# Graph passes of a GNN kernel: rounded part and exact remainder of the table side by side, one 512-column product per count block

## The chip, the cores and the metric

The kernel runs on one core of a Trainium2 chip. The metric is the device time of one execution in microseconds, from start to end on that core. Engines are named as the profile does: PE is TensorE's matmul side, PEld its weight loads, DVE is VectorE, ACT is ScalarE, POOL is GpSimd and SP is SyncE, which here only starts transfers. TensorE's granted clock has two levels, 1.2 and 2.4 GHz; the profile gives it as a share of 2.4 GHz.

## The reference

6250 nodes carry rows of 256 floats; 106250 edges (src, dst), sorted by dst, join them. Four layers follow one another: a hypergraph convolution, a recurrent layer, graph attention and a mixture of experts. The change touches only the first:

```python
def _hypergraph_conv(x, hei, W, b, num_nodes, num_edges):
    xw = x @ W.T
    deg_n = segment_sum(ones, src); deg_e = segment_sum(ones, he)
    edge_feat = (1/deg_e)[:, None] * segment_sum(xw[src], he)
    out = (1/deg_n)[:, None] * segment_sum(edge_feat[he], src)
    return out + b
x = x + prelu(conv2(prelu(conv1(layernorm(x)))) + layernorm(x))
```

Each convolution is two passes over the edges: a pass sums, for every node, the table rows of its neighbours, and divides by the node's degree. Two convolutions make four passes.

## The kernel before, in words

`stage_row_pass` is one pass; it is called four times (s1 "edge", s2 "mid", s3 "edge", s4 "last"). The 6272 padded nodes are 49 blocks of 128. A pass makes its sums in 78 items, in the order that `order_of_items` gives.

24 of them are windows ("D"): the sums of one block of 128 nodes by a dense product. For each window the matrix `counted` in DRAM holds how often each node is a neighbour, as 49 blocks of 128x128 counts. SP loads them in seven chunks of seven blocks (448 KB) into `ring`, which has four slots. The table of the pass lies in SBUF in two parts: `high_half` is the table rounded to the short format in which TensorE takes a product in one pass, `low_half` is what the rounding left. For each count block PE does two products into the same PSUM bank: counts by `low_half` (258 columns, two of them ones, which gives the degree in column 256) and counts by `high_half` (256 columns). That is 98 products with 98 weight loads in a window; the four passes have 4704 count blocks.

54 items are groups ("G") of eight tiles of 128 edges. POOL gathers the rows of the neighbours from DRAM (eight indirect transfers in a group, ring `rows` of three groups), DVE makes the one-hot matrices (`one_group`), and PE multiplies in full precision; a column of ones gives the degree. In s2, s3 and s4 the order is three groups, then 24 times a window and two groups, then three groups. In s1 `counted` does not exist yet: ACT blanks it, DVE finds the places (`make_keys`, `compare`, `make_places`), POOL scatters the counts in four batches after its 44th group, and each batch releases some windows. Items: 44 groups, 17 windows, seven times a group and a window, three groups.

After each item ACT copies the sum out of PSUM into `raw` (line 608; four banks and four `raw` in turn). DVE divides by the degree and does the rest of the node's work (`finish`, lines 655 to 700). In s1 and s2 the result is turned by PE (`turn`), multiplied by the weights (`make`) and stored by ACT. In s4 `finish` also adds the node's own rows (`at_node`, two loads of 128 KB for each item), normalises, for which ACT takes a square root (line 611) that DVE waits for, and the turned rows go to `xt_d`.

What starts the transfers sets the order. SP's queue holds the chunk loads. In s4 it also holds, for each item, two loads of `at_node` (line 464) behind a wait for the item's `x1_ready`, and a store of turned rows (line 472) behind a wait for the store before it (line 471); a chunk load behind them waits with them. ACT's queue holds the stores of results (line 579). For a group the row where a transfer starts is read from SBUF into registers, eight at a time (line 426); each queue and each purpose (`starts_of`) has its own set.

Of the kernel before, what the change touches and what calls it, by code (L numbers as in the profile page):

```python
# [11 lines left out]
F32 = mybir.dt.float32  # L12
# [6 lines left out]
P = 128  # L19
N = 6250  # L20
D = 256
# [299 lines left out]
def stage_row_pass(nc, cst, name, kind, table, to, low, high, acc, degrees=None, w_from=None, bias_from=None, own=None,  # L321
# [15 lines left out]
    lag = 3 if makes else 1  # L337
# [6 lines left out]
    with ExitStack() as ctx:  # L344
# [5 lines left out]
        raw = [room.take(W) for _ in range(4)]  # L350
# [7 lines left out]
        low_half, high_half = low[:].bitcast(F32R), high[:].bitcast(F32R)  # L358
# [5 lines left out]
        if makes:  # L364
# [5 lines left out]
            y = [room.take(D) for _ in range(2)]  # L370
# [16 lines left out]
        if builds:  # L387
# [5 lines left out]
            again_i = room.take(QS * QT).bitcast(I32).rearrange("p (q c) -> p q c", q=QS)  # L393
        last, mid = kind == "last", kind == "mid"
# [14 lines left out]
        deg_out, keyed, placed = sems("deg_out keyed placed", builds)  # L409
        zero_in = sems("zero_in0 zero_in1 zero_in2 zero_in3", builds)  # L410
# [5 lines left out]

        def chunk(n):
            return ring[:, n % CR, :]

# [27 lines left out]
        def _(sp):  # L447
            start = starts_of(mybir.EngineType.SP)

            def load_chunk(n):  # L450
# [4 lines left out]
                if n >= CR and (n - CR) % NG == NG - 1:  # L455
                    sp.wait_ge(group_done, at_d[(n - CR) // NG] + 1)
                elif n >= CR:
                    sp.wait_ge(a_used, (NG - 1) * ((n - CR) // NG) + (n - CR) % NG + 1)
                sp.dma_start(chunk(n), counted[win, :, c * BG * P:(c + 1) * BG * P]).then_inc(a_in[n % CR], 16)

            def load_node(i):
                first = start(i)
                for c in range(2):
                    sp.dma_start(at_node[i % 2][:, c, :], own[c][bass.ds(first, P), :]).then_inc(node_in[i % 2], 16)

            turned_at = starts_of(mybir.EngineType.SP)

            def store_turned(k):
                sp.wait_ge(turned_out, k + 1)
                if k:  # L470
                    sp.wait_ge(xt_stored, 16 * k)
                sp.dma_start(xt_d[:, :, bass.ds(turned_at(k), P)], xt[k % 2]
                             ).then_inc(xt_stored, 16)
# [5 lines left out]
            if kind == "last":  # L479
                for i in range(2):  # L480
                    load_node(i)
# [3 lines left out]
            for g in range(NG):  # L485
                sp.dma_start(low[:, g * BG:(g + 1) * BG, 0:D], blocks_of(table[0:NP_, :])[g]).then_inc(x_in[g], 16)
# [2455 lines left out]
```

## Time and profile before

| | us |
|---|---|
| median of three runs | 5651.27 (5649.14 to 5653.26) |
| the profiled execution | 5648.31 |
| its span | 5646.6 |
| busy in the span: PE, PEld, DVE, ACT, POOL | 4207.9, 3636.0, 2446.8, 952.5, 3341.4 |
| s1, from the end of the opening | 60 to 1256 |
| s2 | 1256 to 1886 |
| s3 | 1886 to 2466 |
| s4 | 2466 to 3160 |
| the other layers | 3160 to 5646 |

The span is the profiled part of the execution; 1.7 us of the execution lie outside it. Busy time of PE is the union of its matmul records, which overlap, so it tells when PE had work and not how fast it went. A full-precision product leaves two matmul records, a product in the short format one. The stages were set apart by the first and last instructions of each pass.

### The profile page before, as it was taken

Reading aid. Unit: us, or ns where it says so; the run is one execution under the profiler, and the core shown is the slowest. Engines: PE = TensorE matmul, PEld = TensorE weight load, DVE = VectorE, ACT = ScalarE, POOL = GpSimd, SP = SyncE. Lnnn points to the kernel's source line nnn. Section 1 sums busy time; section 2 is a strip of 40 time slices with the busy share of each in tenths; the row PEclk is TensorE's granted clock in tenths of the full one; section 3 lists DMA queues with packets and bytes.
Section 4 is the critical chain, followed back from the end, with each engine's and each line's share of the span. In section 5 each row is a group of like instructions: output and inputs, shape, how many; then the busy total and the mean of one; then the engine's idle time right before and its main releaser. Section 6 shows DMA issues by size and latency. Waiting matters only on the chain. (4 is left out here: it accounts for less than half of the span.)

```text
span 5646.6 us, 79810 instructions
## 1 busy us (share of the span) xinstructions
PE 4207.9 (75%) x24806; PEld 3636.0 (64%) x24806; DVE 2446.8 (43%) x6654; ACT 952.5 (17%) x2714; POOL 3341.4 (59%) x3423
## 2 busy tenths in 40 slices
PE   2666156588999699968888699996376667775598
PEld 1444156577999689957878599984254444444487
DVE  7731000013333322235555322236587777776444
ACT  1011000011111100011111243334111111113243
POOL 4776777736666677766656211113677777772555
PEclk8787578798999899989999799998687777777799
DMA  7887145467777688868888308102655555553355
GB/s 275 261 266 257 46 132 156 157 211 255 255 254 252 204 277 280 282 217 270 277 258 280 126 0 241 44 4 80 185 141 142 142 142 142 142 138 129 95 93 88
DMA packets 523932, 1015.66 MB, mean 180 GB/s; under 512 B 92040, under 2 KB 342351, under 8 KB 520055
## 3 DMA queue, kind: packets, MB, share of 16 engines
q1 hardware_dynamic: 312915, 516.25, 27.9%
q0 software_dynamic: 158784, 367.72, 23.7%
q10 hardware_dynamic: 51908, 127.88, 6.6%
q8 instruction: 140, 2.29, 0.2%
q14 instruction: 185, 1.52, 0.1%
HBM read 851.40 MB, written 237.46 MB: 193 GB/s over the span
## 5 line engine op out<-in xcount | busy, mean ns | idle before, releaser
L511 POOL DMA_INDIRECT acc<-table,ids x1296 | 1266.9, 978 | 583.4 <-issue 381.1
L951 PE MATMUL s_part<-low_half,s_ring 128*128 128x258 f32 x4704 | 1193.4, 294 | 339.8 <-DMA s_ring<-counted 339.5
L953 PE MATMUL s_part<-high_half,s_ring 128*128 128x256 f32 x4704 | 1162.6, 287 | 0.0
L951 PEld LDWEIGHTS s_part<-low_half,s_ring 128*128 128x128 f32 x4704 | 917.0, 195 | 355.7 <-issue 239.5
L934 PE MATMUL s_part<-acc 128*128 128x257 f32 x3456 | 882.6, 405 | 244.1 <-DMA acc<-xn_d,ids 182.6
L1831 POOL DMA_INDIRECT at_rows<-h_t,ids x832 | 814.3, 979 | 260.9 <-issue 249.3
L953 PEld LDWEIGHTS s_part<-high_half,s_ring 128*128 128x128 f32 x4704 | 915.8, 195 | 2.1
L934 PEld LDWEIGHTS s_part<-acc 128*128 128x128 f32 x3456 | 683.1, 204 | 354.5 <-DMA acc<-xn_d,ids 189.8
L655 DVE TENSOR_SCALAR s_inv<-acc 128x1 f32<-128x1 f32 x312 | 47.5, 152 | 1891.6 <-ACT acc L608 1880.3
L2236 PE MATMUL at_part<-at_rows,at_onehot 128*128 128x264 f32 x1664 | 575.9, 473 | 4.4 <-DVE at_onehot L2053 4.4
L511 POOL DMA_INDIRECT acc<-xn_d,ids x432 | 428.0, 991 | 206.0 <-issue 126.9
L520 POOL DMA_INDIRECT counted<-acc,s_place x416 | 407.8, 980 | 126.8 <-issue 126.8
L1429 POOL COPY acc<-h 128x125 f32 x160 | 66.7, 417 | 574.5 <-DVE h L1457 574.5
L2236 PEld LDWEIGHTS at_part<-at_rows,at_onehot 128*128 128x128 f32 x1664 | 350.6, 232 | 65.0 <-issue 12.0
L608 ACT ACTIVATE acc<-s_part 128x257 f32<-128x257 f32 x312 | 119.5, 383 | 1041.1 <-PE s_part L953 734.4
L2662 POOL DMA_INDIRECT out<-ex_y,ex_ids x112 | 178.8, 1596 | 165.4 <-DMA out<-ex_y,ex_ids 116.9
L707 DVE TENSOR_TENSOR acc<-s_fixed,rel 128x1024 f32<-128x1024 f32 x216 | 263.9, 1222 | 9.0 <-DVE s_x L660 2.9
L2046 DVE TENSOR_TENSOR at_rows<-at_rows,at_ps_w 128x1024 f32<-128x1024 f32 x208 | 250.7, 1205 | 38.6 <-issue 38.0
L898 PE MATMUL s_psY<-acc 128*128 128x256 f32 x624 | 176.9, 409 | 79.5 <-ACT acc L566 79.5
L1374 PE MATMUL sw_ps<-xs,wih 128*128 x1600 | 189.5, 277 | 1.2 <-PEq L1330 1.2
L898 PEld LDWEIGHTS s_psY<-acc 128*128 128x128 f32 x624 | 123.5, 206 | 102.7 <-ACT acc L560 85.5
L921 PE MATMUL s_part<-acc 128*128 128x257 f32 x432 | 132.7, 389 | 74.0 <-DVE acc L710 48.3
(407 smaller groups left out, 5942.5 us busy)
## 6 DMA issues: line engine op xcount, KB each, us to landing
s_ring<-counted SPq DMA_DIRECT2D x672, 448.0 KB, 5.3
counted<-in_x ACTq DMA_DIRECT2D x24, 3136.0 KB, 15.1
xs_d<-blank SPq DMA_DIRECT2D x38, 1032.0 KB, 12.4
table<-acc ACTq DMA_DIRECT2D x195, 128.0 KB, 2.5
acc<-table,ids POOLq DMA_INDIRECT x1299, 4.5
low_half<-table SPq DMA_DIRECT2D x21, 896.0 KB, 15.1
ex_x<-xs_d SPq DMA_DIRECT2D x60, 258.0 KB, 3.3
at_rows<-h_t,ids POOLq DMA_INDIRECT x832
```

Source lines behind the costliest of these rows:

```text
L511: pool.indirect_dma_start(rows[:, j % R, k, 0:D], None, table[0:NP_, :], bass.IndirectOffsetOnAxis(cst["ids"][:, t:t + 1], 0)).then_inc(ro ...
L520: pool.indirect_dma_start(cst["counted_flat"], bass.IndirectOffsetOnAxis(place[:, q, k:k + 1], 0), times[:, q, k:k + 1], None, bounds_chec ...
L707: dve.tensor_tensor(onehot[:, j % OG], iota.unsqueeze(1).to_broadcast([P, JT, P]), cst["rel"][:, 1, JT * g:JT * g + JT].unsqueeze(2).to_br ...
L898: ins = pe.matmul(psY[:, 0:D], turned_x[k % 2][:, h, :], w[:, h, :], start=(h == 0), stop=(h == 1))
L934: ins = pe.matmul(part[i % 4][:, 0:D + 1], onehot[:, k % OG, t, :], rows[:, k % R, t, 0:D + 1], start=False, stop=(t == JT - 1))
L951: pe.matmul(part[i % 4][:, 0:D + 2], counts_of, low_half[:, c * BG + b, 0:D + 2], start=(c == 0 and b == 0), stop=False)
L953: ins = pe.matmul(part[i % 4][:, 0:D], counts_of, high_half[:, c * BG + b], start=False, stop=(c == NG - 1 and b == BG - 1))
L1374: pe.matmul(ps[u][half][:, q * C:(q + 1) * C], wih[:, kk, col:col + P], xs[:, kk, bass.ds(step, 1), :].rearrange("p a c -> p (a c)"), star ...
L1831: pool.indirect_dma_start(rows[:, t % AHEAD, :], None, table, bass.IndirectOffsetOnAxis(cst["ids"][:, t:t + 1], 0)).then_inc(rows_in[t % A ...
L2046: dve.tensor_tensor(rv[:, :, 0:D].rearrange("p t (h d) -> p t h d", h=H8), rv[:, :, 0:D].rearrange("p t (h d) -> p t h d", h=H8), ps_w[:, ...
L2236: ins = pe.matmul(part[k][:, 0:W], onehot[:, t, :], row, start=(t % JT == 0), stop=False)
L2662: pool.indirect_dma_start(out, bass.IndirectOffsetOnAxis(ids[u][:, c:c + 1], 0), y[u][:, c, :], None, compute_op=ALU.add).then_inc(added[u ...
```

## The change

The two parts of the table become one tile, `both_halves`, with the remainder in columns 0 to 255 of each block and the rounded part in 256 to 511. PE does one product of 512 columns for each count block into a whole PSUM bank. ACT copies 512 columns of a window's sum, and DVE adds the two halves in `finish`. The ones columns are gone. The degrees come otherwise: in s1 DVE sums the seven count blocks of each chunk and then the seven sums (`sum_chunks`), PE multiplies the total by a column of ones in `make` two items later, ACT copies it along with the made row, and DVE finishes an item one item later than before; a chunk's slot is free only when PE and DVE have both read it. In s2 the inverse degrees of all blocks are computed once (`inv_of`), and s2 to s4 read them for windows. In s4 the loads of `at_node` and the stores of turned rows go from SP's queue to ACT's, and SP's queue holds chunk loads alone.

```diff
-                pe.matmul(part[i % 4][:, 0:D + 2], counts_of, low_half[:, c * BG + b, 0:D + 2],
-                          start=(c == 0 and b == 0), stop=False)
-                ins = pe.matmul(part[i % 4][:, 0:D], counts_of, high_half[:, c * BG + b], start=False,
+                ins = pe.matmul(part[i % 4][:], chunk(n)[:, b * P:(b + 1) * P].bitcast(F32R),
+                                both[:, c * BG + b].bitcast(F32R), start=(c == 0 and b == 0),
                                 stop=(c == NG - 1 and b == BG - 1))
...
+            def sum_chunks(k):
+                for c in range(NG):
+                    n = NG * k + c
+                    dve.wait_ge(a_in[n % CR], 16 * (n // CR + 1))
...
+                    dve.tensor_reduce(sums[:, c, :], chunk(n).rearrange("p (b n) -> p n b", n=P), AX.X, ALU.add
+                                      ).then_inc(a_summed, 1)
...
+                dve.tensor_reduce(total_sum, sums.rearrange("p c n -> p n c"), AX.X, ALU.add).then_inc(column_ready, 2)
...
+                pe.matmul(psY[:, D:D + 1], total_sum, cst["ones"][:, 0:1], start=True, stop=True).then_inc(column_out, 1)
...
+                    if halves:
+                        link(dve.tensor_tensor(raw[u][:, 0:D], raw[u][:, 0:D], raw[u][:, D:2 * D], ALU.add))
+                    if halves and not builds:
+                        by = cst["inv_of"][:, items[i][1]:items[i][1] + 1]
...
-                if kind == "last":
-                    sp.wait_ge(x1_ready, i + 1)
-                if kind == "last" and i + 2 < NI:
-                    load_node(i + 2)
-                if kind == "last" and i >= 2:
-                    store_turned(i - 2)
...
+                if kind == "last" and 1 <= i < NI - 1:
+                    load_node(i + 1)
+                if kind == "last" and 3 <= i < NI + 3:
+                    store_turned(i - 3)
...
-                    act.activation(raw[i % 4][:, 0:D + 1], part[i % 4][:, 0:D + 1], ACT.Copy).then_inc(raw_ready, 1)
+                    width = D + 1 if items[i][0] == "G" else 2 * D
+                    act.activation(raw[i % 4][:, 0:width], part[i % 4][:, 0:width], ACT.Copy).then_inc(raw_ready, 1)
```

In ACT's loop the two new steps stand between the store of the item before and the copy of turned rows.

## Rows read from the trace of the kernel before

**Rows 1.** Stretches: us; PE, PEld, DVE, ACT, POOL busy; PEclk, DMA share, GB/s.

```profile
1100.00:1245.00 145.00, 145.00 (x993) 129.80 (x992) 20.01 (x64) 19.33 (x68) 63.00 (x67) 1.00 0.67 219
...
1327.00:1850.00 523.00, 522.78 (x3496) 489.74 (x3495) 171.64 (x437) 72.08 (x207) 356.49 (x368) 1.00 0.76 251
...
1955.00:2428.00 473.00, 457.27 (x3088) 427.64 (x3087) 101.98 (x299) 26.78 (x70) 354.73 (x375) 1.00 0.83 279
...
2537.00:3120.00 583.00, 500.96 (x3221) 470.78 (x3220) 318.56 (x920) 62.16 (x207) 353.27 (x368) 0.92 0.85 272
```

**Rows 2.** Timeline of ScalarE: sum-bank copies of windows; start, duration, what, idle.

```profile
1327.31 0.39 ACT L608 ACTIVATE acc<-s_part 128x257 f32<-128x257 f32 x1 [6.01 <-PE s_part L953]
...
1850.65 0.39 ACT L608 ACTIVATE acc<-s_part 128x257 f32<-128x257 f32 x1 [6.01 <-PE s_part L953]
...
1955.47 0.39 ACT L608 ACTIVATE acc<-s_part 128x257 f32<-128x257 f32 x1 [12.68 <-PE s_part L953]
...
2427.90 0.39 ACT L608 ACTIVATE acc<-s_part 128x257 f32<-128x257 f32 x1 [12.87 <-PE s_part L953]
...
2537.45 0.39 ACT L608 ACTIVATE acc<-s_part 128x257 f32<-128x257 f32 x1 [5.67 <-PE s_part L953]
...
3120.64 0.39 ACT L608 ACTIVATE acc<-s_part 128x257 f32<-128x257 f32 x1 [3.47 <-PE s_part L953]
```

**Rows 3.** Waits (us, times, longest): one of the second pass, two of the fourth.

```profile
POOL acc L511 <- PE s_part L921: 66.0, 25, 3.9
...
PE s_part L951 <- DMA s_ring<-counted: 84.3, 25, 7.1
...
POOL acc L511 <- PE s_part L921: 128.3, 24, 9.7
```

**Rows 4.** Waits of SyncE, fourth pass.

```profile
SPq L464 <- DVE s_x L687: 67.3, 25, 18.5
```

**Rows 5.** Timeline of TensorE: 33 starts apart, 13 starts apart, then eight and four records.

```profile
1337.20 0.28 PE L953 MATMUL s_part<-high_half,s_ring 128*128 128x256 f32 x1
...
1341.13 0.28 PE L951 MATMUL s_part<-low_half,s_ring 128*128 128x258 f32 x1
...
2602.67 0.41 PE L953 MATMUL s_part<-high_half,s_ring 128*128 128x256 f32 x1
...
2605.45 0.41 PE L951 MATMUL s_part<-low_half,s_ring 128*128 128x258 f32 x1
...
1400.24 1.90 PE L934 MATMUL s_part<-acc 128*128 128x257 f32 x8
...
1401.97 1.03 PE L898 MATMUL s_psY<-acc 128*128 128x256 f32 x4
```

**Rows 6.** Timeline of GpSimd, one gather of a run of eight.

```profile
1088.26 0.95 POOL L511 DMA_INDIRECT acc<-xn_d,ids  x1 [0.30 <-issue]
```

**Rows 7.** Fourth pass: ScalarE timeline, a register load, then issues of SyncE.

```profile
2772.70 0.38 ACT L608 ACTIVATE acc<-s_part 128x257 f32<-128x257 f32 x1
...
2776.82 0.20 ACT L611 ACTIVATE acc<-acc 128x1 f32<-128x1 f32 x1 [3.74 <-DVEq L692]
...
2778.02 0.38 ACT L608 ACTIVATE acc<-s_part 128x257 f32<-128x257 f32 x1
...
2602.61 0.20 ACT L611 ACTIVATE acc<-acc 128x1 f32<-128x1 f32 x1 [4.49 <-DVEq L692]
...
2606.39 0.34 ACTq L579 DMA_DIRECT2D x_d<-acc  x1
...
L464 SPq DMA_DIRECT2D acc<-xn_d x78: 347/384/1537, 2471.0 to 3142.2; - x78
...
L472 SPq DMA_DIRECT2D xt_d<-acc x78: 541/565/1268, 2542.7 to 3166.0; - x78
...
DMA to landing us min/median/max: 2.2/3.9/6.9
```

**Rows 8.** One line's instructions: the nearest reduction; ns min/median/max, then starts.

```profile
L1911 DVE TENSOR_REDUCE at_lows<-at_onehot x2: 1208/1214/1219, 4017.4 to 4018.6; 104x8 f32<-104x1024 f32 x2
```

More of the change, by code:

```diff
@@ L318, in skip_to, with stage_row_pass @@
         self.at = at
-def stage_row_pass(nc, cst, name, kind, table, to, low, high, acc, degrees=None, w_from=None, bias_from=None, own=None,
+def stage_row_pass(nc, cst, name, kind, table, to, both, acc, degrees=None, w_from=None, bias_from=None, own=None,
                    builds=False, xt_d=None):
@@ L357, in stage_row_pass @@
         iota = fixed[:, 0:P]
-        low_half, high_half = low[:].bitcast(F32R), high[:].bitcast(F32R)
+        low, high = both[:, :, 0:D], both[:, :, D:2 * D]
         if bias_from is not None:
@@ L369, in stage_row_pass @@
             psY = m.ps(f"{name}_psY", [P, 512])
-            y = [room.take(D) for _ in range(2)]
+            y = [room.take(D + 1) for _ in range(2)]
         if counts:
@@ L454, in load_chunk @@
                         sp.wait_ge(scattered[q], 16 * QT)
[L455 to L458, printed above, removed]
+                if n >= CR:
+                    sp.wait_ge(a_used, n - CR + 1)
+                if builds and n >= CR:
+                    sp.wait_ge(a_summed, n - CR + 1)
                 sp.dma_start(chunk(n), counted[win, :, c * BG * P:(c + 1) * BG * P]).then_inc(a_in[n % CR], 16)
[L461 to L473, printed above, removed]
             if makes:
@@ L587, in blank @@
                 act.dma_start(counted[win], cst["no_edges"]).then_inc(zero_in[q], 16)
+            if kind == "last":
+                for i in range(2):
+                    load_node(i)
             for g in range(NG):
                 act.wait_ge(x_in[g], 16)
-                act.activation(high_half[:, g * BG:(g + 1) * BG], low[:, g * BG:(g + 1) * BG, 0:D], ACT.Copy
+                act.activation(high[:, g * BG:(g + 1) * BG].bitcast(F32R), low[:, g * BG:(g + 1) * BG], ACT.Copy
                                ).then_inc(halved, 1)
@@ L813, in tiles_alone @@
                     dve.wait_ge(moved, n + 1)
+                for bank in (0, 2, 3) if parked else range(4):
+                    dve.memset(part[bank][:], 0.0).then_inc(moved, 1)
                 dve.memset(acc[:], 0.0).then_inc(alone_added, 1)
@@ L886, in turn @@
                 if counts:
-                    pe.matmul(psT[b][0:1, D:D + P], raw[k % 4][:, D:D + 1], cst["ident"][:], start=True, stop=True)
+                    at = 2 * D if narrow and items[k][0] == "D" else D
+                    pe.matmul(psT[b][0:1, D:D + P], raw[k % 4][:, at:at + 1], cst["ident"][:], start=True, stop=True)
                 frm = x[b] if makes else row[b]
```

168 lines of the change are left out of this document (103 added, 65 removed).

## Prediction

> **What bounds the kernel now.** I read the stretches first, since the four passes, which are all that the change touches, may have different limits. Four stretches of the trace without the passes' openings stand in [rows 1]: the end of s1 (1100 to 1245), then the windows of s2, s3 and s4. The reader is to see that PE is busy all of the time in s1's end (145.00 of 145.00 us) and in s2 (522.78 of 523.00), nearly all in s3 (457.27 of 473), and least in s4 (500.96 of 583), where the granted clock falls to 0.92 and the DMA engines are busiest (0.85).
>
> Then the pace. The copies of the first and the last window's sum are 23 windows apart [rows 2], each window with two groups: (1850.65 - 1327.31) / 23 = 22.75 us in s2, (2427.90 - 1955.47) / 23 = 20.54 in s3, (3120.64 - 2537.45) / 23 = 25.36 in s4. A floor for this comes from POOL: a gather takes 0.95 us and the gap before it 0.30 [rows 6], and two groups are 16 gathers: 20.0 us. So s3 runs at POOL's pace, s2 2.75 us above it at PE's, and POOL waits for PE there, 66.0 us in total [rows 3].
>
> s4 is at nobody's pace. PE waits for chunks, 84.3 us in 25 stalls, and POOL waits for PE, 128.3 us [rows 3]. The chunks are late because SP's queue holds them behind the loads of the node's own rows, which wait for DVE, 67.3 us for one of the two x tiles alone [rows 4].
>
> **Part 1, one product for two.** At the high clock 33 starts of the old products take 1341.13 - 1337.20 = 3.93 us, 0.1191 each, and a block of two 0.2382. At the low clock 13 starts take 2.78 us, 0.2138 each [rows 5]. That is 256 columns at 1.2 GHz (0.2133): one column per cycle. At 2.4 GHz the columns would take 0.1067, so 0.0124 of each start are not columns, and the new form pays such a thing once for 512. No old product of this format is so wide. The ends: 0.2133 for a block (columns alone) and 0.2382 (the extra grows with the columns). The nearest row is the full-precision record, whose length is that of 512 cycles: eight take 1.90 us and four 1.03, so one takes 0.2175 [rows 5]. I take 0.217. It saves 0.021 a block, 49 x 0.021 = 1.04 us a window, with both ends between 0 and 1.22. At the low clock it saves nothing.
>
> The Trainium skill ("TensorE: Matmul & The Clock Gate", "Wait — 56ns, not 53.3ns?") gives 215.7 ns between starts at 512 columns and 2.4 GHz, and some 62 ns of sequencer time for a matmul when the hardware decoder is off; by that page the window would save 1.1 us, and two instructions (weights and product) of 62 ns would explain the 0.1191. The trace agrees with the second as far as it goes.
>
> s2 is at PE's pace, so all of it counts: 24 x 1.04 = 25 us. The new pace, 21.7, stays above POOL's 20.0, and only chunks that come late could take some back. s3 has POOL's floor: at most 24 x (20.54 - 20.02) = 12 us, at least 0; PE's wait for gathers and chunks shrinks only in part, and I take 6.
>
> **Part 2, degrees in s1.** DVE gets seven reductions of 896 elements a window. The nearest row reduces 1024 in 1.214 us [rows 8], so 1.06 each, 7.4 us and 1.1 for the total. It reads the counts with a stride, which that row does not; twice as long would be 17. PE needs 49 x 0.217 + 1.3 for turning and making, 12 us, a window. Up to 12 DVE is hidden; at 17 it would hold the chunk slots, and each of the seven windows of s1's end would grow by 4 or 5 us. The 17 windows ahead of them wait for scatters on POOL, whatever PE does. One item's delay of `finish` costs nothing while `turn` comes half an item later still. PE's added column product is bound by one full-precision record, 0.2 us. So s1's end, where PE is the pace: 7 x (1.04 - 0.2) = 6 us saved; ends -8 and +30.
>
> **Part 3, the wider copy and the added halves.** ACT's copy of 512 columns costs between nothing and another 0.38 us over [rows 7]; I take 0.2, and DVE's addition about what the two dropped degree instructions gave back. In s1, s2 and s3 both lie beside PE. In s4 they count 0.3 a window.
>
> **Part 4, the queues of s4.** This is the largest term. SP's queue is free, so PE's 84.3 us of chunk waits and the low clock after them should mostly go. PE's own pace would be s3's 20.5 less 1.0, plus 0.6 for two transposes an item: 20. But ACT now issues three more transfers an item, in order with the copies that DVE waits for. The loop ACT-DVE-ACT in [rows 7]: from the copy of the sum to the square root 2776.82 - 2772.70 = 4.12 us, from there to the next copy 1.20. Into that second stretch go two loads (0.36 each, by 0.384 and the shorter one of in_x) and a store (0.565), with gaps of 0.1: 1.6 us. So 6.9 an item, 20.8 for three, 21.1 with part 3. The register loads come on top: the store after a square root starts 3.78 us later where one lies between, against 0.2 without [rows 7], so 3.6 us for eight groups, and there are now three sets on ACT: 2 / 8 x 3 x 3.6 = 2.7 us a window. Sum: 23.8 us a window, against 25.36. That ACT becomes the pace is what is late next. The ends: 21.6, if the register loads hide and only the DMA engines count (0.85 x 25.36 [rows 1]), and 27, if chunks and ACT delay each other. Saved: 24 x 1.56 = 37 us.
>
> DMA traffic is the same. The Trainium skill ("DMA: Bandwidth & Descriptors", "Issuing engines are not separate DMA queues") says that transfers started by different engines run on the same 16 DMA engines and interleave. By that page s4 gains no bandwidth by the move, only the order, and the floor of 21.6 stands.
>
> **Sum.** 6 + 25 + 6 + 37 = 74 us off the profiled execution's 5648.31 (span 5646.6 and 1.7 around it): 5574. The median of the runs lies 3 us above that execution, so 5577. The stages after 3160 are untouched.
>
> **Rivals.**
> - The free SP queue decides s4, and ACT's added issues hide in its waits: 21.6 us a window, 24 x 3.76 = 90 off in s4, 127 in all: 5524. For it: ACT is idle some 4 us of each item. Against it: DVE waits for ACT in just that loop.
> - s4 gains nothing: ACT's queue gives back all that SP's gave, 25.4 a window. 37 off in all: 5614. For it: the sum above leaves only 1.56 us of 25.
> - The wide product costs two narrow ones, 0.238 a block: PE saves nothing, s1's end pays 1.5 us; only s4's 37 stay: 5615. Against it: the low-clock rows show one column per cycle.
> - Slower than before: ACT stands still at its store of turned rows until the store before it has landed (median 3.9, longest 6.9 us [rows 7]). As long as a landing takes less than the loop's 6.9 us it costs nothing. With the landings at 10 us, because chunks now come without pause on engines already busy 0.85, the item takes 10 and the window 30: 24 x 4.6 = 110 more in s4, 37 less elsewhere: 5724. It decides from 27.4 us a window on, a mean landing of 9 us.
> - The change does not do what it says, since s1 takes its other program or chunks are held by DVE from the first window: no change, 5651.
>
> **How the numbers follow.** The forecast, with s4 between 22.8 and 24.8 a window, 5553 to 5601: 0.50. Free queue 5524: 0.16. Nothing in s4: 0.16. Wide product at the old price: 0.08. Slower: 0.06. No change: 0.04. Faster by over 0.2% (11 us, about what a measurement of this kernel can tell) holds for the first four: 0.90; within it 0.04; slower 0.06. The range must reach both the free queue's case and the two near 5615, with a few us for their own spread: 5520 to 5630; it leaves out about a tenth to a fifth.
>
> **What would show it.** Starts of the 512-column products 0.216 to 0.218 apart where PEclk is 1.0 (0.238 refutes part 1). The pace of s2 at 21.7 (22.7: the gain is lost to chunks or ACT). The pace of s3 between 20.0 and 20.5, with POOL hardly waiting for PE. In s4 PE's wait for chunks well under 84 us, the items of ACT 6.9 apart, and gaps of 3.6 us by register loads on its queue; a pace of 23.8. DVE's reductions near 1.06 us. The prediction is wrong most easily in s4: if PE waits there for turned rows or free banks more than it waited for chunks, ACT has taken SP's place.

## The result and the profile after

| | before | after |
|---|---|---|
| median of ten runs, us | 5650.2 (5642.7 to 5658.0) | 5629.4 (5624.6 to 5637.5) |
| ratio | | 0.9965, 95% interval 0.9955 to 0.9974 |
| the profiled execution, us (span) | 5648.31 (5646.6) | 5628.76 (5627.0) |

The kernel is 21 us faster. The prediction had 74 less, 5577 us; the time after, 5629.4, lies just inside the upper end of its range of 5520 to 5630. In the tables below a stage ends with ScalarE's last copy of a sum. The "opening" is the time from there to the copy of the first window's sum, the pace is that of 23 windows with two groups each.

| | s1 ends | s2: length, opening, pace | s3 | s4 |
|---|---|---|---|---|
| before | 1244.3 | 641.1, 83.1, 22.75 | 575.1, 70.1, 20.54 | 695.7, 77.0, 25.36 |
| after | 1252.3 | 626.9, 78.8, 22.31 | 571.3, 71.3, 20.11 | 686.4, 70.3, 25.20 |
| predicted change | -6 | -25 | -6 | -37 |
| measured change | +8.0 | -14.2 | -3.8 | -9.3 |

What comes behind s4 took 2490.3 us before and 2490.2 after. So the four stages hold all of the result, and each fell short of its term (each stage is read from one trace of either kernel). The stretches of after that answer to [rows 1] are these (us; PE, PEld, DVE, ACT, POOL busy; PEclk, DMA share, GB/s), first the end of s1, then s2, s3 and s4:

```profile
1103.00:1253.00 150.00, 145.20 (x655) 111.51 (x653) 118.12 (x138) 20.16 (x65) 61.60 (x65) 1.00 0.64 210
1320.00:1845.00 525.00, 523.85 (x2424) 442.70 (x2423) 175.52 (x417) 78.24 (x210) 372.52 (x378) 1.00 0.77 256
1945.00:2415.00 470.00, 455.90 (x1987) 370.78 (x1987) 106.75 (x279) 32.10 (x70) 355.72 (x376) 1.00 0.83 284
2515.00:3095.00 580.00, 493.28 (x2105) 394.86 (x2106) 324.76 (x896) 64.74 (x207) 361.64 (x376) 0.95 0.83 276
```

PE issues a third fewer instructions in s2 (2424 for 3496) and is still busy all of the time: busy time is the union of records and does not tell that products became cheaper. In s1's end PE, busy without a break before, now has 5 us of gaps and DVE went from 20.01 to 118.12 us. In s4 the clock rose only from 0.92 to 0.95 and the DMA share did not rise.

The windows' copies on ScalarE, for [rows 2] (start, duration, what, idle before):

```profile
1331.10 0.60 ACT L608 ACTIVATE acc<-s_part 128x512 f32<-128x512 f32 x1 [5.75 <-PE s_part L998]
...
1844.19 0.60 ACT L608 ACTIVATE acc<-s_part 128x512 f32<-128x512 f32 x1 [5.77 <-PE s_part L998]
...
2520.74 0.59 ACT L608 ACTIVATE acc<-s_part 128x512 f32<-128x512 f32 x1
...
3100.36 0.60 ACT L608 ACTIVATE acc<-s_part 128x512 f32<-128x512 f32 x1
```

(1844.19 - 1331.10) / 23 = 22.31 in s2 and (3100.36 - 2520.74) / 23 = 25.20 in s4. In s2 the copy waits for the product, as before. In s4 it waits for nothing that the profile names: the sum was long ready when ACT came to it.

The price of a product, for [rows 5]: the timeline of PE from four instants on gives the rest of one run of 28 products each time (start, duration, what, count):

```profile
1347.66 5.68 PE L998 MATMUL s_part<-both_halves,s_ring 128*128 128x512 f32 x24
...
1348.82 4.52 PE L998 MATMUL s_part<-both_halves,s_ring 128*128 128x512 f32 x19
...
1351.78 1.56 PE L998 MATMUL s_part<-both_halves,s_ring 128*128 128x512 f32 x6
...
1352.71 0.63 PE L998 MATMUL s_part<-both_halves,s_ring 128*128 128x512 f32 x2
```

From 24 left to 2 left, 22 starts take 1352.71 - 1347.66 = 5.05 us, 0.2295 each with the chunk boundaries in it; the 13 from 1348.82 to 1351.78 take 0.2277 each. The median start of s2 is 0.2275 behind the one before it. Forecast: 0.216 to 0.218.

DVE in s1, timeline of one window. The degree's reductions are the new work (the answer to [rows 8]):

```profile
879.14 1.74 DVE L807 TENSOR_REDUCE acc<-acc 128x128 f32<-128x896 f32 x1
880.80 0.41 DVE L663 TENSOR_TENSOR acc<-acc 128x256 f32<-128x256 f32 x1
...
881.82 0.36 DVE L678 TENSOR_SCALAR acc<-acc,s_inv 128x256 f32<-128x256 f32 x1
882.41 11.60 DVE L802 TENSOR_REDUCE acc<-s_ring 128x128 f32<-128x896 f32 x7 [0.23 <-DVE acc L678]
894.10 1.74 DVE L807 TENSOR_REDUCE acc<-acc 128x128 f32<-128x896 f32 x1
```

One takes 1.7 us, not 1.06, and DVE has no gap: from one total to the next 894.10 - 879.14 = 14.96 us, which is the pace of the windows there. Before, they were 13.2 apart.

The waits of the fourth pass, for [rows 3] (us, times, longest):

```profile
POOL acc L491 <- PE s_part L969: 113.4, 26, 7.8
...
ACT acc L540 <- issue: 89.5, 23, 6.3
ACT acc L540 <- DMA x_d<-s_x: 73.9, 24, 6.0
...
ACT acc L540 <- DMA x_d<-acc: 59.5, 15, 6.2
PE s_psT L929 <- DVE acc L715: 57.4, 24, 5.3
...
PE s_part L998 <- DMA s_ring<-counted: 28.0, 30, 1.9
```

PE's wait for chunks fell from 84.3 to 28.0, as forecast. In its place PE waits 57.4 us for the rows that it is to turn, and POOL still waits 113.4 for PE. The new rows are ACT's: the copy of turned rows (L540) comes behind the landing of a transfer (73.9 and 59.5 us) or behind what the profile calls issue (89.5). The timeline of ACT shows what happens there, the answer to [rows 7]:

```profile
2573.05 0.36 ACTq L560 DMA_DIRECT2D x_d<-acc  x1
2577.36 0.34 ACTq L569 DMA_DIRECT2D acc<-in_x  x1
...
2738.88 0.56 ACTq L575 DMA_DIRECT2D xt_d<-acc  x1
2739.54 0.39 ACT L540 ACTIVATE acc<-s_psT 128x256 f32<-128x256 f32 x1 [2.44 <-PE s_psT L929]
2739.82 0.38 ACT L608 ACTIVATE acc<-s_part 128x257 f32<-128x257 f32 x1
2743.95 0.20 ACT L611 ACTIVATE acc<-acc 128x1 f32<-128x1 f32 x1 [3.75 <-DVEq L710]
2744.14 0.36 ACTq L560 DMA_DIRECT2D x_d<-acc  x1
2744.65 0.36 ACTq L569 DMA_DIRECT2D acc<-in_x  x1
2745.10 0.45 ACTq L569 DMA_DIRECT2D acc<-xn_d  x1
2748.03 0.56 ACTq L575 DMA_DIRECT2D xt_d<-acc  x1
2748.70 0.38 ACT L540 ACTIVATE acc<-s_psT 128x256 f32<-128x256 f32 x1 [4.55 <-DMA x_d<-acc]
2748.98 0.59 ACT L608 ACTIVATE acc<-s_part 128x512 f32<-128x512 f32 x1
```

The first two rows are a register load: 4 us between two issues. The others are one item: copy to copy 2748.98 - 2739.82 = 9.16 us instead of 6.9. Between the second load (done at 2745.55) and the store of turned rows at 2748.03 ACT stands still for 2.5 us, because the store before it, issued at 2738.88, landed only at 2747.98, 9.1 us later. 15 items of the pass have such a gap, 27 us in all. The row of that copy names a landing in `x_d`, which came last, though the queue stood at its wait for `xt_d`; so the names in the rows of L540 do not tell which transfer held ACT.

### The profile page after: what moved, and what is told of

The parts are those of the page before. It is cut to its first block and busy times, and to the rows that moved or that the text cites. A ratio compares the mean times of both kernels' runs of the same rounds, so it can differ in the third digit from the quotient of the medians.

```text
span 5627.0 us, 70908 instructions
## 1 busy us (share of the span) xinstructions
PE 4162.7 (74%) x20150; PEld 3353.7 (60%) x20150; DVE 2790.1 (50%) x6820; ACT 970.9 (17%) x2714; POOL 3359.6 (60%) x3423
## 5 line engine op out<-in xcount | busy, mean ns | idle before, releaser
L998 PE MATMUL s_part<-both_halves,s_ring 128*128 128x512 f32 x4704 | 1169.9, 403 | 288.9 <-DMA s_ring<-counted 287.6
L998 PEld LDWEIGHTS s_part<-both_halves,s_ring 128*128 128x128 f32 x4704 | 879.0, 191 | 521.8 <-issue 233.2
L982 PE MATMUL s_part<-acc 128*128 128x257 f32 x3456 | 890.1, 407 | 255.2 <-DMA acc<-xn_d,ids 192.3
L2281 PE MATMUL at_part<-at_rows,at_onehot 128*128 128x264 f32 x1664 | 562.1, 463 | 4.0 <-DVE at_onehot L2098 4.0
L802 DVE TENSOR_REDUCE acc<-s_ring 128x128 f32<-128x896 f32 x168 | 280.4, 1730 | 239.6 <-DMA s_ring<-counted 234.4
L663 DVE TENSOR_TENSOR acc<-acc 128x256 f32<-128x256 f32 x96 | 40.7, 424 | 675.0 <-ACT acc L608 675.0
L608 ACT ACTIVATE acc<-s_part 128x257 f32<-128x257 f32 (+1 forms) x312 | 139.7, 448 | 918.2 <-PE s_part L998 598.2
L1419 PEld LDWEIGHTS sw_ps<-xs,wih 128*128 128x128 f32 x1600 | 185.1, 194 | 1.5 <-issue 1.5
L540 ACT ACTIVATE acc<-s_psT 128x256 f32<-128x256 f32 x234 | 87.6, 374 | 563.1 <-PE s_psT L929 309.3
```

Source lines behind the costliest of these rows:

```text
L802: dve.tensor_reduce(sums[:, c, :], chunk(n).rearrange("p (b n) -> p n b", n=P), AX.X, ALU.add).then_inc(a_summed, 1)
L982: ins = pe.matmul(part[i % 4][:, 0:D + 1], onehot[:, k % OG, t, :], rows[:, k % R, t, 0:D + 1], start=False, stop=(t == JT - 1))
L998: ins = pe.matmul(part[i % 4][:], chunk(n)[:, b * P:(b + 1) * P].bitcast(F32R), both[:, c * BG + b].bitcast(F32R), start=(c == 0 and b == ...
L1419: pe.matmul(ps[u][half][:, q * C:(q + 1) * C], wih[:, kk, col:col + P], xs[:, kk, bass.ds(step, 1), :].rearrange("p a c -> p (a c)"), star ...
L2281: ins = pe.matmul(part[k][:, 0:W], onehot[:, t, :], row, start=(t % JT == 0), stop=False)
```

## The experiments

Unless it is said otherwise an experiment is the changed kernel with one edit; its stages are compared with those of after. e2 to e5 were executed once each. How well a stage repeats is seen from s3, which lay between 570.1 and 575.5 in all experiments but e4 (595.9), which has one more transfer in its opening, though the product and the distance of the blocks differ among them. s2 in the form of after lay between 626.9 and 629.5 in seven traces. s1 repeats less well: its end lay between 1252.3 and 1266.3 in six traces of one and the same program (e1 1263.7, e11 1266.3), and most of the difference is there before the first window. So s1 is read below from the sum of its 45th group, the first behind the 17 windows, to its last sum.

Batches of runs were made on different chips, and the kernel before took between 5648.8 and 5661.9 us beside them. A whole time is therefore best read as a ratio to the kernel before of the same batch, and a difference between stages of two batches can hold some of that spread.

**e1: queues of s4 put back.** The loads of node rows and the stores of turned rows return to SP's queue, in their old order.

```diff
+                if kind == "last":
+                    sp.wait_ge(x1_ready, i + 1)
+                if kind == "last" and i + 2 < NI:
+                    load_node(i + 2)
+                if kind == "last" and i >= 2:
+                    store_turned(i - 2)
...
-                if kind == "last" and 1 <= i < NI - 1:
-                    load_node(i + 1)
-                if kind == "last" and 3 <= i < NI + 3:
-                    store_turned(i - 3)
```

> The changed kernel with one part undone: in the fourth pass the loads of the node's own rows and the stores of turned rows stand in SyncE's queue again, as before the change. Theory A (the move only exchanged stalls: PE no longer waits for chunks, but ScalarE now waits for the landing of the stores and for three register sets): the fourth pass's pace is within 0.5 us of the changed kernel's 25.20 a window, and the whole within 12 us of 5629. Rival B (the move gained much and the wide product lost it in that pass): pace 26.5 or more, the whole 30 us longer. Rival C (the move cost): pace below 24, the whole 20 us or more shorter.

s4 710.1, pace 26.19: in this trace 24 us more than after, and 14 more than before. PE waits 100.0 us for chunks, against 84.3 before. The whole times say less. The median is 5653.0, ratio 0.998 (0.9967 to 0.9993), where the change has 0.9965: putting the queues back costs about 8 us of the whole, not 24, and the two intervals overlap. The trace is that of the longest of the twelve executions (5665.9), and no trace of the kernel before was taken in this batch. So the move is worth something between 8 and 24 us beside the wide product. That the wide product costs s4 14 us where the queues are the old ones is not shown: e1 is 11 us below the kernel before by its ratio, and s1 with 8 more, s2 with 14 less and s3 with 4 less, as in after, already make 10.

**e7: s1 makes two products again.** The ones columns return; for them the blocks of the table lie 514 elements apart, in all four passes, and the two parts of a block 258, so that the one product of s2 to s4 reads its 512 columns as two pieces.

```diff
-                both = gm.sb("both_halves", [P, NB, 2 * D])
+                both = gm.sb("both_halves", [P, NB * (2 * D + 2) + 2])
...
+                                if builds:
+                                    pe.matmul(part[i % 4][:, 0:D + 2], counts_of, both[:, c * BG + b, 0:D + 2].bitcast(F32R),
+                                              start=at_first, stop=False)
+                                    ins = pe.matmul(part[i % 4][:, 0:D], counts_of, high[:, c * BG + b].bitcast(F32R),
+                                                    start=False, stop=at_last)
+                                else:
+                                    ins = pe.matmul(part[i % 4][:].rearrange("p (h c) -> p h c", h=2), counts_of,
+                                                    sides[c * BG + b].bitcast(F32R), start=at_first, stop=at_last)
```

> The changed kernel with the first pass in the old form: two products a block, degree from two columns of ones, no sums on VectorE; passes two to four as changed. Theory A (VectorE's strided sums hold the chunk slots in the first pass): its windows run at 13.2 us again where they ran at 14 to 15, the pass ends 8 us earlier, the whole is 6 to 10 us below the changed kernel's 5629. Rival (the loss of 8 us there has another cause, such as the longer copy or the later stages): no difference beyond 3 us.

5643.1 us, ratio 0.9959 (0.9942 to 0.9976), which the change's 0.9965 can't be told from; 6 to 10 us less were expected. s1 ends at 1244.2, where it ended before, and takes 141.8 us from its 45th group's sum on: the +8 is s1's new program. But s2, where there was still one product of 512 columns, went back to 640.1, as if nothing had been gained there. That was expected by no theory; e12, e13 and e15 take it up.

**e2: the reduction reads in line.**

```diff
-                        dve.tensor_reduce(sums[:, c, :], chunk(n).rearrange("p (b n) -> p n b", n=P), AX.X, ALU.add
+                        dve.tensor_reduce(sums[:, c, :], chunk(n).rearrange("p (n b) -> p n b", n=P), AX.X, ALU.add
```

> The changed kernel with the seven sums of a chunk taken over neighbouring elements instead of elements 128 apart; the degrees of the first pass's windows are then other numbers, the work is the same in size. Theory A (the stride costs): a reduction of 896 takes about 1.0 us instead of 1.73, and the first pass's windows run at 12.5 to 13.2 us. Rival (the reduction costs that by itself, stride or not): 1.7 us and windows of 15 us as before.

The groups of DVE (count, then busy us and mean ns), after first:

```profile
L802 DVE TENSOR_REDUCE acc<-s_ring 128x128 f32<-128x896 f32 x168 | 280.4, 1730 | 239.6 <-DMA s_ring<-counted 234.4 <-DVE s_x L678 3.7 <-DVE acc L678 1.4
```

```profile
L802 DVE TENSOR_REDUCE acc<-s_ring 128x128 f32<-128x896 f32 x168 | 178.7, 1084 | 311.6 <-DMA s_ring<-counted 304.9 <-DVE s_x L678 3.7 <-DVE acc L678 1.4
```

1084 ns in line (the forecast's 1.06), 1730 strided. The windows of s1 that follow one another come 13.2 apart again, and its end, from the sum of its 45th group to its last sum, takes 141.3 us (before 141.4, after 148.4). So the stride is s1's loss. Five more traces with the strided sums have 146.6 to 150.0 there, and five more without sums 141.4 to 141.8; so the sums cost this stretch 5 to 9 us. The 17 earlier windows wait for scatters and lost almost nothing: the 45th group's sum comes at 1103.9, before at 1102.9. But without the loss there is no gain either: the 7 x 0.52 = 3.6 us that cheaper products should bring to the seven last windows don't show.

**e3: narrower products.** One product of 384, 192 or 128 columns for each block in s2, s3 and s4.

```diff
+        narrow_to = {"s1": 2 * D, "s2": 384, "s3": 192, "s4": 128}[name]
...
+                                cols = 2 * D if (c == 0 and b == 0) else narrow_to
```

> The changed kernel with products of 384 columns in the second pass, 192 in the third and 128 in the fourth, except the first of each window, which stays 512; the other columns' sums are left out. Starts apart at the high clock: by theory A (a fixed 0.012 to 0.014 us goes with every product of this format) 0.173, 0.093 and 0.067 us. By rival B (weights and product together never start faster than 0.119, and wide ones pay columns alone) 0.160 to 0.163, 0.119 and 0.119. By rival C (fixed part and a floor both) 0.173, 0.119 and 0.119.

PE's timeline, a window's first three chunks. After has one row for 512 columns; e3 has 384 and 128 (the row is named by its first product, which is 512 wide), and then 14 products of 128 columns at 2.4 GHz and 14 at 1.2:

```profile
1340.68 5.13 PE L998 MATMUL s_part<-both_halves,s_ring 128*128 128x512 f32 x21
```

```profile
1340.07 4.07 PE L1000 MATMUL s_part<-both_halves,s_ring 128*128 128x512 f32 x21
...
2733.10 2.76 PE L1000 MATMUL s_part<-both_halves,s_ring 128*128 128x512 f32 x21
...
2632.83 1.76 PE L1000 MATMUL s_part<-both_halves,s_ring 128*128 128x128 f32 x14
2635.77 3.36 PE L1000 MATMUL s_part<-both_halves,s_ring 128*128 128x128 f32 x14 [1.17 <-DMA s_ring<-counted]
```

From 512 to 384 columns 20 products save 5.13 - 4.07 = 1.06 us, 0.053 each: 128 columns at 2.4 GHz are 0.0533. At these widths the columns cost one cycle each; what is left of 0.2275 is 0.014, for 384 (median 0.174) also 0.014, and for the 256 of before 0.0124. It is paid once a product and does not shrink with width. From 384 to 128 columns 1.31 us are saved, 0.066 each, where 256 columns would be 0.107: the medians are 0.112 at 192 and 0.110 to 0.114 at 128, a floor near 0.11. The old products of 256 stood just above it. At the low clock 128 columns start every 0.213 us (median of 411 starts), as the 256 of before do, and 512 columns every 0.427 (after and e13). In s4 the cheapest products of all gave 706.0 instead of 686.4, though they are cheaper than the wide ones at either clock; so PE's product price is not what limits s4. The granted clock of s4 fell with them, to 0.77 between 2510 and 3110, where after has 0.95; what that cost was not measured.

**e4: no store of turned rows in s4.**

```diff
-                act.dma_start(xt_d[:, :, bass.ds(turned_at(k), P)], xt[k % 2]).then_inc(xt_stored, 16)
+                act.sem_inc(xt_stored, 16)
```

> The changed kernel without the stores of turned rows in the fourth pass (and their register sets and waits); the scratch they fill is filled once in the second pass from the input instead, so that later layers compute on other numbers and the second pass is longer. Theory A (ScalarE's queue, one thing after another, is the fourth pass's pace): it loses 3 x 0.65 us of issue, one register set (0.9) and the landing waits (27.2 us in 23 windows, 1.2) a window: 25.2 to 21.2, or to 22 if the DMA engines or GpSimd hold it. Rival B (TensorE or the chunks set the pace): 24.5 or more. Rival C (the landing waits alone count, the issues hide): 24.0.

s4 631.5, pace 23.14. The store and its register load are worth 2.06 us a window. The pace did not reach the 21 to 22 of theory A, and is below the 24.0 and 24.5 of the others.

**e5: one register set.** ACT's three purposes share one set of row starts, which now also keeps the eight groups behind, so that it loads eight of them 7 times and not 21.

```diff
-            stored_at, node_at, turned_at = (starts_of(mybir.EngineType.Activation) for _ in range(3))
+            stored_at = node_at = turned_at = starts_of(mybir.EngineType.Activation)
```

> The changed kernel, ScalarE's queue keeping one set of row starts for its three purposes in the fourth pass, so 7 register loads of eight instead of 21. Theory A: 14 loads of 3.6 us less on the queue that is the pace, 50 us less in the pass, so 23.2 us a window instead of 25.2. Rival B (they hide beside waits for TensorE and the DMA engines): 24.8 or more.

s4 645.6, 41 us less; pace 23.63. 14 loads of 3.6 us are 50, so most of each showed. An item without a stall takes 6.8 us here, copy to copy (2537.45 - 2530.65 in its timeline), as the forecast had it.

**e6: the degrees by two-input additions.** DVE halves the counts by additions instead of the strided reduction; with e5's edit.

```diff
-                        dve.tensor_reduce(sums[:, c, :], chunk(n).rearrange("p (b n) -> p n b", n=P), AX.X, ALU.add
-                                          ).then_inc(a_summed, 1)
+                        dve.tensor_tensor(sums[:, c, 0:3 * P], chunk(n)[:, 0:3 * P], chunk(n)[:, 3 * P:6 * P], ALU.add)
...
+                    tree_step(dve.tensor_tensor(sums[:, 0:3], sums[:, 0:3], sums[:, 3:6], ALU.add))
```

> The changed kernel with the one register set of the run before, and in the first pass the seven sums of a chunk replaced by one addition of 384 neighbouring elements, one copy of 128, and a tree of six additions for each window (same result). Theory A: both limits go, the first pass ends at 1245 instead of 1252 to 1255, the fourth is 40 to 50 us shorter: the whole 5575 to 5590 on a chip where the changed kernel takes 5629, a ratio to before of 0.987 to 0.990. Rival (each hides behind another limit): 0.995 or more.

5617.8 us, ratio 0.9939 (0.9926 to 0.9953). s4 as in e5 (646.4), but s1 ended at 1276.2, 24 us late. The stretch of the scatters took 555 us instead of 533, and the scatters themselves 430 us instead of 408. DVE and POOL in e6's timeline:

```profile
739.12 0.98 POOL L502 DMA_INDIRECT counted<-acc,s_place  x1 [0.30 <-issue]
...
740.35 1.76 DVE L816 TENSOR_TENSOR acc<-acc 128x1536 f32<-128x1536 f32 x1
740.40 2.56 POOL L502 DMA_INDIRECT counted<-acc,s_place  x1 [0.30 <-issue]
742.14 2.14 DVE L818 TENSOR_TENSOR acc<-acc 128x512 f32<-128x512 f32 x3
743.27 1.15 POOL L502 DMA_INDIRECT counted<-acc,s_place  x1 [0.30 <-issue]
```

A scatter is issued 0.05 us after an addition of 1.76 us began and takes 2.56 instead of 0.98. All 57 of e6's 416 scatters that took over 1.05 us overlap such an addition; in after, with reductions in their place, two did. This fits the Trainium skill ("SBUF — State Buffer", "SBUF: two separate sides"): a DVE instruction with two inputs in SBUF and a GpSimd instruction that reads SBUF exclude each other, and the later one waits for the whole of the earlier.

**e10: the kernel before with the queues of s4 moved, and nothing else.** (Against the kernel before.)

```diff
-                if kind == "last":
-                    sp.wait_ge(x1_ready, i + 1)
-                if kind == "last" and i + 2 < NI:
-                    load_node(i + 2)
-                if kind == "last" and i >= 2:
-                    store_turned(i - 2)
...
+                if kind == "last" and 1 <= i < NI - 1:
+                    load_node(i + 1)
+                if kind == "last" and 3 <= i < NI + 3:
+                    store_turned(i - 3)
```

> The kernel before with one part of the change alone: in the fourth pass the loads of the node's own rows and the stores of turned rows stand in ScalarE's queue. Theory A (that queue is the pace, and the pass hardly sees the product): the same pace as in the changed kernel less the wider copy and the addition, 24.8 to 25.3 a window, the whole 5 to 15 us below before. Rival B (the wide product gained its 0.5 us a window there too): 25.6 or more, the whole equal to before.

5631.1 us, ratio 0.9964 (0.995 to 0.9978): all of the change's gain. s4 679.0, 16.7 less than before, and 7.4 less than after.

**e13: the wide product alone**, in s2, s3 and s4, with the queues of before and s1 of before; blocks 514 apart, the rounded part in the first 256 columns. So its product is not quite that of the change. (Against the kernel before.)

```diff
+        split = builds
...
+                                else:
+                                    ins = pe.matmul(part[i % 4][:], counts_of, both[:, c * BG + b, 0:2 * D].bitcast(F32R),
+                                                    start=at_first, stop=at_last)
```

> The wide product by itself: passes two to four with one 512-column product a block, the wider copy, the added halves and the stored inverse degrees; the first pass in two products with ones columns behind each block, and the fourth pass's transfers on SyncE's queue as before the change. Theory A (the wide product saves 0.5 us a window where TensorE is the pace, and the copy and addition cost as much in the fourth pass): second pass 627 to 629 us long instead of 641, third within 4 of 571 to 575, fourth 5 to 15 longer than 696; the whole within 10 us of before, ratio 0.998 to 1.001. Rival B (the fourth pass gains too): ratio 0.995 or less. Rival C (the old s4 length of 710 us in the run with the queues back was a slow chip, not the product): fourth pass 690 to 700.

5655.3 us, ratio 0.9992 (0.998 to 1.0004): no change. s2 640.5 (before 641.1) and s4 711.3 (before 695.7). The 15.6 more in s4 come from traces of two batches and are not borne out by the whole: with the other stages as they are they would make it 11 us longer, and the interval ends at 2. So the wide product at this distance is worth nothing, in s2 for certain, and its price in s4 under the old queues stays open.

**e11: the store of turned rows ahead of the node loads**, with e5's edit.

```diff
-                if kind == "last" and 1 <= i < NI - 1:
-                    load_node(i + 1)
                 if kind == "last" and 3 <= i < NI + 3:
                     store_turned(i - 3)
+                if kind == "last" and 1 <= i < NI - 1:
+                    load_node(i + 1)
```

> The changed kernel with one register set on ScalarE's queue, and the store of turned rows issued before the two node loads of its item instead of behind them. With one register set alone the wait for the store before it was 41.8 us between the first and the last window's sum, in 20 waits. Theory A (the store lands late since it queues behind two loads of 128 KB): the waits fall under 15 us and the fourth pass runs at 22.3 to 22.8 us a window instead of 23.63. Rival B (it lands late since the DMA engines are full): the waits stay, 23.4 or more, since the order only moves them.

s4 638.3, pace 23.33, 7 us less than e5; in all 0.989 (0.9869 to 0.9911). The pace is nearer to rival B's 23.4 than to theory A's 22.3 to 22.8. The stalls for the landing went from 42 us in 20 items (e5) to 13 in 12. ACT's waits of the fourth pass, of e11:

```profile
ACT acc L541 <- issue: 120.0, 42, 6.4
...
ACT acc L541 <- DMA x_d<-s_x: 50.5, 18, 4.1
...
ACT acc L541 <- DMA x_d<-acc: 23.6, 9, 3.4
```

The same three rows of e5 have 67.2, 75.6 and 37.8: what went from the landings came back as issue. All that ACT stood idle ahead of this copy, under whatever name, went from 229 us to 220, about what the pass gained: of 29 us less stalling the pace shows 7, and another limit lies just below.

Nor did the landings themselves change much. From issue to landing of the store of turned rows, first in e5, then in e11:

```profile
DMA to landing us min/median/max: 2.3/5.6/10.9
...
DMA to landing us min/median/max: 2.4/5.5/10.9
```

So the two loads ahead of it are not what makes it land late, or only a small part. On SP's queue, where it landed after 3.9 us [rows 7], it stood behind the same two loads. What the e5 trace does show is that the 14 stores beside which no chunk load was issued (from 3 us ahead of the store to its landing) landed after 3.4 us (median), and the 9 beside five chunk loads after 8.5. Before the change the chunk loads stood behind the store in one queue. That chunk loads running beside it are the cause is a reading of these rows; no run tests it.

**e12: e11, with the two old products in s1 and s4**, and blocks 514 apart.

```diff
+        split = (builds or last)
...
+                                if split:
+                                    wide = D + 2 if builds else D
+                                    pe.matmul(part[i % 4][:, 0:wide], counts_of,
+                                              both[:, c * BG + b, D:D + wide].bitcast(F32R), start=at_first, stop=False)
```

> Both of the other's steps on ScalarE's queue, the wide product in passes two and three only, two products of 256 columns in the fourth (with the stored inverse degrees, a copy of 256 columns and no addition) and of 258 and 256 in the first. Theory A (each part is kept where it pays): first pass ends as before at 1242 to 1245, second 627, third 571, fourth 610 to 635; the whole 5560 to 5580, a ratio to before of 0.984 to 0.988. Rival B (the fourth pass is held by GpSimd and the DMA engines, not by ScalarE's queue any more): fourth 640 or more, ratio 0.989 or more.

5586.7 us, 0.9873 (0.9851 to 0.9895). s4 is 638.2 with two products, a narrow copy and no addition, 638.3 with one product and both: in this state neither form costs there. (638.2 lies between theory A's 635 and rival B's 640.) s1 ends at 1244.0 and s2 is 639.8, as in e7 and e13.

**e15: e12, with blocks 512 apart in s2 to s4.**

```diff
+        across = 2 * D + 2 if builds else 2 * D
+        flat_both, both = both, both[:, 0:NB * across].rearrange("p (b c) -> p b c", b=NB)
```

> The run before (two products in the first and fourth pass, wide product in the second and third, ScalarE's queue with one register set and the turned store first) with one edit: blocks of the table lie 512 elements apart in passes two to four instead of 514, the first pass keeps 514 for its ones columns. With 514 the wide products started 0.2335 us apart, in the changed kernel 0.2275. Theory A (the distance of the blocks costs, in the product and in the opening of a pass, 85.9 us against 78.8): 0.2275 again, second pass 627 to 629 us instead of 639.8, third 571, the whole 10 to 15 us less than the 5587 of that run, ratio to before 0.983 to 0.986. Rival (it was the chip or the other layout of the parts): 0.233, 640 us, ratio 0.987 or more.

5570.6 us, ratio 0.986 (0.9843 to 0.9876), 78 below the runs of the kernel before beside it, where the change gave 21. Over e12 the whole shows no sure gain, as the intervals overlap; the stage does: s2 is 631.2 instead of 639.8, in seven traces of the form of after 626.9 to 629.5. The first three chunks of a window, in e12 (and e13), then in e15, against the 5.13 of after:

```profile
1362.05 5.28 PE L1005 MATMUL s_part<-both_halves,s_ring 128*128 128x512 f32 x21
...
1415.88 5.15 PE L1007 MATMUL s_part<-both_halves,s_ring 128*128 128x512 f32 x21
```

Between e12 and e15 only the distance of the blocks differs: 0.13 us for 20 products, 0.0065 each, and over all of s2 the median start went from 0.233 to 0.229. The paces, 22.54 and 22.33, are 0.2 us a window apart, 5 us in s2, and the opening gave 4.5 more, 85.9 to 81.4 (e7 and e13: 85.2 and 85.8). After, with the remainder first in the block, has 0.2275 and an opening of 78.8, so about a quarter of the way back is not explained by the distance. Why the distance matters was not shown.

## Why the prediction was wrong, step by step

**Part 1, s2: right mechanism, term mis-sized.** The step that failed is the choice of 0.217 between 0.2133 and 0.2382. It rested on the full-precision record's length. The extra 0.0124 that the prediction itself read from [rows 5] was a price of each product, and e3 shows it again as 0.014 at 384 and at 512: 0.2133 + 0.014 = 0.2275. A window saves 49 x 0.0107 = 0.52, not 1.04; measured 0.44, 10 us over the pass, and another 4 in its opening. That s2 is at PE's pace was right: its copies still wait for products. One step came true by luck. The 0.2138 at the low clock [rows 5] was read as one column per cycle, but e3 has 0.213 there for 128 columns too, so that row could not tell columns from a floor; what bears the reading out is the 0.427 of 512 columns.

The Trainium skill's 215.7 ns ("TensorE: Matmul & The Clock Gate", "Wait — 56ns, not 53.3ns?"), which the prediction set beside its own figure, does not hold for this format here. Nor does the trace agree, as the prediction had it, with two instructions of 62 ns as the explanation of 0.1191: e3's narrow products start 0.110 to 0.114 apart at the high clock, below the 0.124 us of two times 62 ns (an estimate from that section), and 0.213 at the low one.

**s3: within what repeats.** -3.8 against -6, pace 20.11 between the 20.0 and 20.5 forecast. But e10, whose products are the old ones, has 571.4, so none of it can be put down to the product. The -6 is neither borne out nor refuted.

**Part 2, s1: wrong sign, +8 for -6.** The failed step is the price of a reduction. 1.06 was right for a read in line (e2: 1.084); strided it is 1.73, and eight of them with the item's own work are 14.96 us, above PE's 13.2. The prediction named this case (twice as long would be 17) and did not choose it; it also gave it 4 or 5 us for each of the seven last windows, where the pass lost 7 in all, as a group stands between two of these windows. The 17 windows that wait for scatters were indeed free. The 6 us that cheaper products should have saved did not come either: with sums that hide (e2) the end of s1 is as long as before.

**Part 3.** ACT's copy went from 0.39 to 0.60, forecast 0.2 more. The addition takes 0.41. In s2 nothing of them shows beside PE, as said. In s4 0.3 a window was forecast: with the queues moved the wide form cost 7.4 us in the pass (e10's 679.0 to 686.4), 0.3 a window, by one trace each. With the old queues the traces of e1 and e13 have 14 and 16 us more than before, but the whole times don't bear them out.

**Part 4, s4: the largest miss, 28 of the 53 us.** PE's wait for chunks went as said, the stall-free item of 6.9 was measured as 6.8, and the register loads were real: e5 took 14 away and gained 41. The step that failed is the one that let the landing of the store of turned rows cost nothing below 6.9 us, and so took stall-free items and register loads for the whole pace. The prediction took the landing from SP's queue (median 3.9, longest 6.9 [rows 7]). On ACT's queue it is longer (9.1 in the item shown; in e5 median 5.6, longest 10.9): 27 us of stalls in after, 1.1 a window, where 1.4 are missing. The forecast's rival on the slower side named this mechanism, and also the chunk loads beside it as the reason; the stalls are there, at a part of the price given for them. But the landing is not shown to be the 1.4. When e11 took 29 us of such stalls away the pass gained 7, so other waits stood behind them. That SP gives its waits to ACT, and ACT becomes the bound, was right in its first half; e5 and e4 show that ACT's queue sets much of the pace. How much of it is ACT alone is open.

What holds s4 at 23.3 once loads of registers and landings are gone is open. Three items of 6.8, a third of a register load a window (1.1) and e11's stalls (0.5) make 22.0; neither the products (e12), nor the store (e4, 23.14), nor PE's chunks (15.7 us of waits in e11) is the other 1.3. The DMA engines, busier there than in after (0.88 in e11's windows, 0.83 in after's), are not excluded.

**The rivals.** "The wide product costs two narrow ones" was wrong as put, 0.2275 against 0.238, yet its sum of 5615 is the one nearest to the time measured, for another reason: what s2 gains (14) is given back by s1 (8) and by the wide form in s4 (7), so that e10, without the wide product, has the same ratio as the change. "s4 gains nothing", 5614, is nearly as near, and mostly right: s4 gained 9 of 37. The free queue at 21.6 a window was reached by no run.

## What to carry to other kernels

Split a measured pitch into columns and a fixed part before widening an instruction, and give the fixed part to each instruction that remains. When transfers move to the queue of an engine that also computes, price the whole queue as one serial loop: issues, register loads, and the landing of every store that is waited for, which need not be what it was on the old queue. A stall removed is not time gained: add up all the waits ahead of an instruction before and after, under whatever name. An edit with several parts deserves each part alone: here the queues alone gave all the gain (e10), and undoing the wide product where it brought nothing, with one set of registers and the store moved forward, gave 78 us.

## What the runs showed of the hardware

- At 2.4 GHz a product in the short format with its own weights costs its columns at one per cycle plus about 0.014 us at 384 and 512 columns, and never less than about 0.11 (e3). At 1.2 GHz 512 columns take 0.427 us (after, e13), 256 take 0.214 (before) and 128 still 0.213 (e3).
- With blocks of the moving operand 514 elements apart instead of 512, a product of 512 columns starts every 0.233 us instead of 0.229 (e12, e15).
- DVE reduces 896 values in 1.084 us when they lie side by side and in 1.730 when each is 128 elements from the next (e2).
- A two-input addition on DVE holds up GpSimd's indirect transfers: 0.98 us becomes up to 2.56 (e6). A reduction does not: 195 scatters of after run beside one, and none took over 1.08.
- Loading eight row starts into registers holds ACT's queue for some 3.6 us ([rows 7]; 14 fewer gave 41 us, e5).
- The store of turned rows lands after 3.9 us from SP's queue (before, median) and after 5.6 from ACT's (e5), behind the same two loads in both.
